# A fused attention and feed-forward layer: the causal triangles added to the scores by TensorE instead of multiplied into the weights by VectorE

## The chip, the cores and the metric

One Trainium2 chip; the program runs on 8 NeuronCores, each with one of the 8 sequences of the batch, with the same weights and without communication between cores. The time is device microseconds of the slowest core. Before the change it was 2825.03 us, the median of three runs (2822.97 to 2827.07). The engines are named as in the profile: PE is TensorE's matmuls, PEld its weight loads, DVE VectorE, ACT ScalarE, POOL GpSimd, SP SyncE.

## The reference

For one sequence x of shape [2048, 2048], a layer of attention and a feed-forward layer, each behind a layer norm and with a residual:

```python
q = rope(rmsnorm((ln(x) @ wq).reshape(s, 16, 128)))           # 16 heads of 128
latent = ln(x) @ w_kv_down                                     # [2048, 512]
v = latent @ wv
k = rmsnorm(concat(rope(latent @ w_k_rope), latent @ w_k_nope))
scores = einsum('qd,kd->qk', q, k) / sqrt(128)                 # per head
scores = where(tril, scores, finfo.min)                        # causal
attn = softmax(scores)
x = x + (attn @ v) @ wo
h = einsum('sd,fd->sf', ln(x), W1)                             # 8192 wide
a = gelu(clip(round(h / 0.1), -32768, 32767) * 0.1)
x = x + einsum('sf,df->sd', a, W2)
```

What matters here is `tril`: a key may weigh on a query only if it does not come after it.

## The kernel before

Each engine has one queue of instructions, written out by hand in program order, and engines wait for one another on semaphores. The program has three parts. In the first, the first projections are made. In the second, the attention, 294 numbered slots run one after the other. In the third, the rest of the output projection and the feed-forward layer run as dense streams of 128x512 matmuls.

**The attention.** Keys and queries are cut into blocks of 128. A unit is one head and one pair of query blocks (2qq and 2qq + 1, 256 queries); there are 4 groups of 4 heads and 8 pairs, 128 units. A unit has 2qq + 2 key blocks, so units are 16 to 2 tiles long, and in each group the long ones come first and the short ones last. All tiles stand in one list, `TILES`, and a slot n takes four of them:

- PE makes the scores of slot n (`score`, L1326 and L1329): keys are the stationary operand, 256 queries stream, and the result goes to one of two PSUM pairs `sp`, 128 keys on the partitions by 4 x 256 queries.
- ACT takes the exponential of the whole 128x1024 block to `pt` in bf16 (L1162). No maximum is subtracted; a fixed bias `nb` bounds it.
- PE weighs the values with `pt` two slots later (`weigh`, L1358), 129 columns each, since a column of ones beside the values gives the denominator. The sums of one unit stand in PSUM bank 4.
- DVE ends a unit (`av_out`, L908 and L912): reciprocal, product, and the result to `avt`. PE then transposes `avt` (L1291) and DVE copies that back (L893).

Between scores and weighing PE has pieces of the projections of the next group (Q with L1234, K with L1255, V with L1261, and in the last group the output projection with L1271) and transposes of finished tokens (L1286), all of it placed by the tables `PIECES` and `T_AT`. Their evacuation goes through ACT (L1121, L1125), DVE (L836, L838, rope L850 to L854, norm L861 and L863, copies L872, L884, L888) and POOL (L676 and its own rope and norm). All transposes go through PSUM bank 7, so that each waits until the copy of the one before has freed it (`s_TE`).

**The causal part.** Only the last two key blocks of a unit touch the diagonal (`is_diag`). For block 2qq all 256 queries are computed, and the first 128 columns hold a triangle. For block 2qq + 1 only the second 128 queries are computed (`half_only`, L1326), and they hold a triangle. So there are two triangles to a unit. In the program before, DVE multiplies both with one instruction over 2 x 128 columns of `pt`, by the 0/1 triangle `tri` (`mask`, L921); it waits for the exponential (`s_exp`), and PE's weighing of this half slot waits for it (`s_msk`). In DVE's queue `mask(n - 1)` stands in slot n behind `av_out` and ahead of the copies of V, the norm, the copies of the transposes and the reduction.

Of the kernel before, what the change touches and what calls it, by code (L numbers as in the profile page):

```python
# [42 lines left out]
NSLOT = 288  # L43
# [29 lines left out]
def is_diag(n4):  # L73
    g, qq, hh, kt, first, final = TILES[n4]
    return kt >= 2 * qq


HALF_MASK = [is_diag(2 * h) for h in range(2 * NSLOT)]
MASK_UPTO = [sum(HALF_MASK[:h + 1]) for h in range(2 * NSLOT)]
STARTS = [TILES[2 * h][4] for h in range(2 * NSLOT)]  # L80
ENDS = {}
for _u, _h in UEND.items():
# [257 lines left out]
def build_nc():  # L340
# [63 lines left out]
    ident = sb("ident", [128], BF16, MISC)  # L404
    tri = sb("tri", [128], BF16, MISC + 256)
# [33 lines left out]
    def view(ap, off, dims):  # L439
        return bass.AP(ap.tensor, ap.offset + off, [[ap.ap[0][0], 128]] + dims)  # L440
# [11 lines left out]
    with contextlib.ExitStack() as stk:  # L452
# [7 lines left out]
        def sem(name):  # L460
            return stk.enter_context(nc.semaphore(name))
# [56 lines left out]

        s_S = sem("s_S")
        s_exp = sem("s_exp")  # L520
        s_msk = sem("s_msk")
        s_av = sem("s_av")
        s_avE = sem("s_avE")

# [86 lines left out]
        def gpsimd_prog(g):  # L611
# [11 lines left out]
            for f in range(16):  # L623
# [2 lines left out]
            g.memset(half, -0.5)  # L626
            g.memset(posh, 0.5)
            g.memset(ident, 1.0)
            g.memset(tri, 1.0).then_inc(s_fill, 1)
            g.wait_ge(s_fill, 1)  # L630
            g.affine_select(ident, ident, pattern=[[-1, 128]], compare_op=OP.is_equal, fill=0.0,
                            base=0, channel_multiplier=1)
            g.affine_select(tri, tri, pattern=[[1, 128]], compare_op=OP.is_ge, fill=0.0,
                            base=0, channel_multiplier=-1).then_inc(s_cst, 1)
            def ln_pow(k):
                g.wait_ge(s_st, k + 1)
# [121 lines left out]
        def vector_prog(v):  # L758
# [153 lines left out]
                v.tensor_tensor(avt[u % 4], view(bank[4], 0, [[129, 2], [1, 128]]),  # L912
                                view(rl, 0, [[1, 2], [0, 128]]), OP.mult).then_inc(s_avE, 1)

            def mask(n):
                for h in (2 * n, 2 * n + 1):
                    if HALF_MASK[h]:
                        blk = view(pt[n % 3], 128, [[128, 2], [1, 128]]) if h % 2 == 0 else \
                            view(pt[n % 3], 512, [[256, 2], [1, 128]])
                        v.wait_ge(s_exp, n + 1)  # L920
                        v.tensor_tensor(blk, blk, view(tri, 0, [[0, 2], [1, 128]]), OP.mult  # L921
                                        ).then_inc(s_msk, 1)

            def wo_add(wi, src, ready):
                i, dq = wi // 4, wi % 4
                xs = xd[xd_of(i)][:, 512 * dq:512 * dq + 512]
# [91 lines left out]
            for n in range(0, END):  # L1018
# [2 lines left out]
                    av_out(ENDS[2 * a - 1])  # L1021
                if 0 <= a < NSLOT and 2 * a in ENDS and kind_of(a) == "B":
                    av_out(ENDS[2 * a])
                if 1 <= n <= NSLOT:
                    mask(n - 1)
                for e in ENDED.get(n - 1, []):
                    if PROJ[e][0] == "V" and PROJ[e][3] >= 0:
                        v_copy(e)
# [166 lines left out]
        def tensor_prog(t):  # L1195
# [105 lines left out]
            def score(n):  # L1301
# [14 lines left out]
                for p in range(4):  # L1316
                    g, qq, hh, kt, first, final = TILES[4 * n + p]
                    if hh == 0 and first:
                        t.wait_ge(s_TE, max(t_of("Q", g, 2 * qq), t_of("Q", g, 2 * qq + 1)) + 1)
                    if hh == 0 and qq == 7:  # L1320
                        t.wait_ge(s_TE, t_of("K", g, kt) + 1)
                    o = pair[n % 2]
                    key = kT[:, hh, kt * 128:(kt + 1) * 128]
                    if half_only(4 * n + p):
                        at = p_col(4 * n + p, 1)
                        mm = t.matmul(o[:, at:at + 128], key, q_block(4 * g + hh, 2 * qq + 1, 1),  # L1326
                                      start=True, stop=True)
                    else:
                        mm = t.matmul(o[:, p * 256:p * 256 + 256], key,  # L1329
                                      q_block(4 * g + hh, 2 * qq, 2), start=True, stop=True)  # L1330
                mm.then_inc(s_S, 1)

            def weigh(h):
                n = h // 2
                if HALF_MASK[h]:
                    t.wait_ge(s_msk, MASK_UPTO[h])
                else:
                    t.wait_ge(s_exp, n + 1)
                if h == 0:
                    t.wait_ge(s_cst, 2)  # L1340
                    kind, g, k, slot = PROJ[LAST_P0[4]]
# [221 lines left out]
```

## Time and profile before

| | value |
|---|---|
| median of 3 runs | 2825.03 us |
| the profiled execution | 2826.49 us, of which its span is 2824.9 us |
| spans of the eight cores | 2811.1 to 2824.9 us |
| PE busy | 2719.5 us, 96% of the span |
| DVE busy | 950.2 us, 34% |
| ACT busy | 696.8 us, 25% |
| POOL busy | 415.0 us, 15% |

The profile page is of core 0, the slowest. Its records lack some matmuls (16095 of them against 16384 weight loads), which shows as short idle times that are none; core 1 has all of them, and so rows on waits are taken from core 1. In the timeline a row merges several instructions of one kind: its first number is the start of the first, the second the time from there to the end of the last, and a bracket gives the idle time of the engine before it and who ended it. A matmul is listed with its whole latency; how far apart matmuls follow is read from the difference of the starts.

### The profile page before, as it was taken

What the parts mean: (1) busy time and instruction counts of PE and PEld (TensorE: products, weight loads), DVE (VectorE), ACT (ScalarE), POOL (GpSimd) and SP (SyncE); (2) the same over time, 40 slices, a digit from 0 to 9 for tenths busy, and PEclk for the clock granted to TensorE, in tenths of its full rate; (3) what the DMA queues carried; (4) which work ended last, traced back from release to release, by engine and by line L of the source; (5) the groups of instructions that cost most, each with busy time, mean ns of one, the idle gap of its engine ahead of it and who ended that gap; (6) DMA issues with size and microseconds to landing.
All of it is one profiled execution on the core that took longest, in us unless ns stands there. A gap on an engine that the chain in (4) does not pass through costs nothing.

```text
span 2824.9 us, 45839 instructions; the slowest of 8 cores (2811.1 to 2824.9 us)
## 1 busy us (share of the span) xinstructions
PE 2719.5 (96%) x16095; PEld 1422.9 (50%) x16384; DVE 950.2 (34%) x2205; ACT 696.8 (25%) x886; POOL 415.0 (15%) x723
## 2 busy tenths in 40 slices
PE   6899999899899999999999999999999999999999
PEld 5656666566565444444444444444444444444444
DVE  5765665756445543330002331002331001332000
ACT  3546666666552111110001110000111000111000
POOL 2555564746310000000000000000000000000000
PEclk9999999999999999999999999999999999999999
DMA  9138987898955739765665455665545665545662
GB/s 226 61 76 113 106 113 106 107 118 118 153 148 157 212 120 252 209 194 181 183 180 170 151 159 176 196 185 165 155 150 166 200 194 171 152 154 166 184 194 89
DMA packets 114619, 445.63 MB, mean 158 GB/s; under 512 B 13792, under 2 KB 20192, under 8 KB 106208
## 3 DMA queue, kind: packets, MB, share of 16 engines
q1 hardware_dynamic: 90432, 335.72, 38.1%
q0 software_dynamic: 14752, 90.19, 22.9%
q10 hardware_dynamic: 9216, 16.78, 1.9%
q8 instruction: 141, 2.31, 0.4%
q14 instruction: 78, 0.64, 0.1%
HBM read 499.25 MB, written 100.66 MB: 212 GB/s over the span
## 4 chain that ended last, share of the span: by engine, by line
PE 91%; issue 2%; DVE 2%; DVEq 1%; POOL 1%; ACT 1%; DMA 0%; POOLq 0%; ACTq 0%
PE b L1491 16%; PE sp L1491 16%; PE b L1463 16%; PE sp L1463 16%; PE b L1234 6%; PE sp L1443 5%; PE b L1358 4%; PE sp L1329 3%; PE b L1271 2%; PE b L1227 1%; PE b L1261 1%; PE b L1255 1%; PE b L1286 1%; PE sp L1227 1%; POOL rs L676 1%
## 5 line engine op out<-in xcount | busy, mean ns | idle before, releaser
L1175 ACT ACTIVATE act<-t 128x512 bf16<-128x512 f32 x256 | 161.1, 629 | 1382.2 <-DVE t L1074 1382.2
L1491 PE MATMUL b<-wr,act 128*128 128x512 bf16 x2008 | 441.2, 379 | 2.1
L1491 PE MATMUL sp<-wr,act 128*128 128x512 bf16 x2008 | 441.2, 379 | 2.1
L1463 PE MATMUL sp<-ln2T,wr 128*128 128x512 bf16 x2006 | 440.3, 379 | 2.2
L1463 PE MATMUL b<-ln2T,wr 128*128 128x512 bf16 x2006 | 440.1, 379 | 2.2
L1162 ACT ACTIVATE pt<-sp,nb 128x1024 bf16<-128x1024 f32 (+2 forms) x288 | 306.5, 1067 | 234.2 <-PE sp L1329 214.0
L1491 PEld LDWEIGHTS b<-wr,act 128*128 128x128 bf16 x2048 | 200.4, 98 | 241.6
L1463 PEld LDWEIGHTS b<-ln2T,wr 128*128 128x128 bf16 x2048 | 200.4, 98 | 241.6
L1491 PEld LDWEIGHTS sp<-wr,act 128*128 128x128 bf16 x2048 | 200.4, 98 | 241.6
L1463 PEld LDWEIGHTS sp<-ln2T,wr 128*128 128x128 bf16 x2048 | 200.3, 98 | 241.4
L1358 PE MATMUL b<-vt,pt 128*128 128x129 bf16 x2176 | 176.2, 222 | 16.2 <-DVE avt L912 14.7
L1358 PEld LDWEIGHTS b<-vt,pt 128*128 128x128 bf16 x2176 | 148.0, 99 | 85.5 <-issue 28.1
L1069 DVE TENSOR_SCALAR t<-b 128x512 f32<-128x512 f32 x128 | 88.5, 692 | 278.4 <-PE b L1463 278.4
L1069 DVE TENSOR_SCALAR t<-sp 128x512 f32<-128x512 f32 x128 | 88.6, 692 | 275.4 <-PE sp L1463 275.4
L676 POOL TENSOR_TENSOR rs<-se,half 128x4 f32<-128x4 f32 x128 | 139.6, 1091 | 239.8 <-DVE se L838 239.8
L1091 DVE TENSOR_TENSOR xr<-sp,xr 128x512 f32<-128x512 f32 x32 | 22.1, 692 | 418.8 <-PE sp L1491 418.8
L1091 DVE TENSOR_TENSOR xr<-b,xr 128x512 f32<-128x512 f32 x32 | 22.0, 691 | 419.0 <-PE b L1491 418.9
L1234 PE MATMUL b<-wqa,lb 128*128 128x512 bf16 x602 | 149.1, 382 | 6.0 <-DVE vt L872 2.2
L1074 DVE TENSOR_SCALAR t<-t 128x512 f32<-128x512 f32 x256 | 109.5, 428 | 43.1 <-issue 43.0
L1329 PE MATMUL sp<-qT,kT 128*128 128x256 bf16 x768 | 120.7, 274 | 0.0
L836 DVE TENSOR_REDUCE ss<-sqf 128x4 f32<-128x512 f32 x128 | 86.7, 678 | 17.4 <-ACT sqf L1121 17.2
L1234 PEld LDWEIGHTS b<-wqa,lb 128*128 128x128 bf16 x640 | 60.6, 99 | 60.6 <-issue 8.7
(157 smaller groups left out, 2282.2 us busy)
## 6 DMA issues: line engine op xcount, KB each, us to landing
wr<-w1b SPq DMA_DIRECT2D x256, 512.0 KB, 4.1
wr<-w2b SPq DMA_DIRECT2D x256, 512.0 KB, 4.3
w1b<-w1p POOLq DMA_DIRECT2D x64, 512.0 KB, 13.9
w2b<-w2p POOLq DMA_DIRECT2D x64, 512.0 KB, 9.0
xa<-x SPq DMA_DIRECT2D x16, 1024.0 KB, 9.6
xd<-x SPq DMA_DIRECT2D x16, 1024.0 KB, 8.3
x2s<-xd SPq DMA_DIRECT2D x16, 1024.0 KB, 4.4
xr<-x2s SPq DMA_DIRECT2D x64, 256.0 KB, 4.9
```

The costliest lines, as they stand in the source:

```text
L676: g.tensor_tensor(rs[m % 4], se[m % 4], half, OP.pow).then_inc(s_rs, 1)
L836: v.tensor_reduce(ss[m % 4], sqf, axis=AX, op=OP.add).then_inc(s_sq, 1)
L1069: v.tensor_scalar(t1[k % 2], bank[4 * (tb % 2) + fc % 4], M32, -M32, OP.add, OP.add).then_inc(s_f1a, 1)
L1074: v.tensor_scalar(t2[k % 2], t1[k % 2], 32767.0, -32768.0, OP.min, OP.max).then_inc(s_f1b, 1)
L1162: s.activation(pt[n % 3][:, lo:hi], pair[n % 2][:, lo:hi], AF.Exp, bias=nb, scale=ROOT_DK).then_inc(s_exp, 1)
L1175: s.activation(act[:, fc, :], t2[fc % 2], AF.Gelu_apprx_tanh, scale=0.1).then_inc(s_gel, 1)
L1234: return t.matmul(bank[BANK[e]], lb[:, tc, dc, :], (wqb if g == 1 else wqa)[:, dc, :], start=(dc == 0), stop=(dc == 15))
L1329: mm = t.matmul(o[:, p * 256:p * 256 + 256], key, q_block(4 * g + hh, 2 * qq, 2), start=True, stop=True)
L1358: mm = t.matmul(bank[4][:, qc * 129:qc * 129 + 129], pt[n % 3][:, at:at + 128], vt[:, kt, hh, :], start=(first and qc == qcs[0]), stop=(fi ...
L1443: mm = t.matmul(bank[wi % 4], q_block(h, c, 1), wo_of(dq, h), start=(h == 0), stop=(h == 15))
L1463: mm = t.matmul(bank[4 * (tb % 2) + fc % 4], wt[:, dc * 128:(dc + 1) * 128], ln2T[:, dc, (3 - tb) * 512:(4 - tb) * 512], start=(dc == 0), ...
L1491: return t.matmul(bank[b0 + tcl], act[:, fc, tcl * 128:(tcl + 1) * 128], wt[:, fs * 512:(fs + 1) * 512], start=(fc == 0), stop=(fc == 63))
```

## The change

The triangle `tri` now holds 0.0 where a key may weigh and -1e30 elsewhere. After the score matmul of a tile with a triangle, PE adds a second matmul into the same 128 columns of PSUM: stationary operand the identity, streaming operand `tri`, 128 columns, without clearing the sum. The exponential then gives 0 there. `mask`, its semaphore and PE's wait for it go; PE's weighing waits for the exponential alone.

```diff
--- before.py
+++ after.py
@@ -75,8 +75,6 @@
     return kt >= 2 * qq
 
 
-HALF_MASK = [is_diag(2 * h) for h in range(2 * NSLOT)]
-MASK_UPTO = [sum(HALF_MASK[:h + 1]) for h in range(2 * NSLOT)]
 STARTS = [TILES[2 * h][4] for h in range(2 * NSLOT)]
 ENDS = {}
 for _u, _h in UEND.items():
@@ -518,7 +516,6 @@
 
         s_S = sem("s_S")
         s_exp = sem("s_exp")
-        s_msk = sem("s_msk")
         s_av = sem("s_av")
         s_avE = sem("s_avE")
 
@@ -626,11 +623,11 @@
             g.memset(half, -0.5)
             g.memset(posh, 0.5)
             g.memset(ident, 1.0)
-            g.memset(tri, 1.0).then_inc(s_fill, 1)
+            g.memset(tri, 0.0).then_inc(s_fill, 1)
             g.wait_ge(s_fill, 1)
             g.affine_select(ident, ident, pattern=[[-1, 128]], compare_op=OP.is_equal, fill=0.0,
                             base=0, channel_multiplier=1)
-            g.affine_select(tri, tri, pattern=[[1, 128]], compare_op=OP.is_ge, fill=0.0,
+            g.affine_select(tri, tri, pattern=[[1, 128]], compare_op=OP.is_ge, fill=-1.0e30,
                             base=0, channel_multiplier=-1).then_inc(s_cst, 1)
             def ln_pow(k):
                 g.wait_ge(s_st, k + 1)
@@ -912,15 +909,6 @@
                 v.tensor_tensor(avt[u % 4], view(bank[4], 0, [[129, 2], [1, 128]]),
                                 view(rl, 0, [[1, 2], [0, 128]]), OP.mult).then_inc(s_avE, 1)
 
-            def mask(n):
-                for h in (2 * n, 2 * n + 1):
-                    if HALF_MASK[h]:
-                        blk = view(pt[n % 3], 128, [[128, 2], [1, 128]]) if h % 2 == 0 else \
-                            view(pt[n % 3], 512, [[256, 2], [1, 128]])
-                        v.wait_ge(s_exp, n + 1)
-                        v.tensor_tensor(blk, blk, view(tri, 0, [[0, 2], [1, 128]]), OP.mult
-                                        ).then_inc(s_msk, 1)
-
             def wo_add(wi, src, ready):
                 i, dq = wi // 4, wi % 4
                 xs = xd[xd_of(i)][:, 512 * dq:512 * dq + 512]
@@ -1021,8 +1009,6 @@
                     av_out(ENDS[2 * a - 1])
                 if 0 <= a < NSLOT and 2 * a in ENDS and kind_of(a) == "B":
                     av_out(ENDS[2 * a])
-                if 1 <= n <= NSLOT:
-                    mask(n - 1)
                 for e in ENDED.get(n - 1, []):
                     if PROJ[e][0] == "V" and PROJ[e][3] >= 0:
                         v_copy(e)
@@ -1323,19 +1309,21 @@
                     key = kT[:, hh, kt * 128:(kt + 1) * 128]
                     if half_only(4 * n + p):
                         at = p_col(4 * n + p, 1)
-                        mm = t.matmul(o[:, at:at + 128], key, q_block(4 * g + hh, 2 * qq + 1, 1),
-                                      start=True, stop=True)
+                        t.matmul(o[:, at:at + 128], key, q_block(4 * g + hh, 2 * qq + 1, 1),
+                                 start=True, stop=False)
+                        mm = t.matmul(o[:, at:at + 128], ident, tri, start=False, stop=True)
                     else:
+                        diag = is_diag(4 * n + p)
                         mm = t.matmul(o[:, p * 256:p * 256 + 256], key,
-                                      q_block(4 * g + hh, 2 * qq, 2), start=True, stop=True)
+                                      q_block(4 * g + hh, 2 * qq, 2), start=True, stop=not diag)
+                        if diag:
+                            mm = t.matmul(o[:, p * 256:p * 256 + 128], ident, tri,
+                                          start=False, stop=True)
                 mm.then_inc(s_S, 1)
 
             def weigh(h):
                 n = h // 2
-                if HALF_MASK[h]:
-                    t.wait_ge(s_msk, MASK_UPTO[h])
-                else:
-                    t.wait_ge(s_exp, n + 1)
+                t.wait_ge(s_exp, n + 1)
                 if h == 0:
                     t.wait_ge(s_cst, 2)
                     kind, g, k, slot = PROJ[LAST_P0[4]]
```

By the list of tiles PE gets 256 matmuls of 128 columns with their weight loads (two to each of 128 units), and DVE loses 128 instructions.

On PE, this is a slot near the end of the second group, where units have four tiles. The line numbers of the scores are L1326 (128 queries) and L1329 (256 queries) before, and L1312 and L1317 after; L1314 and L1320 are the two new calls. Before:

```order
L1358 MATMUL b<-vt,pt_113 128x129 x7
L1326 MATMUL sp<-qT,kT 128x128
L1329 MATMUL sp<-qT,kT 128x256 x2
L1326 MATMUL sp<-qT,kT 128x128
L1286 MATMUL b<-ident,tok_120 128x128 x4
L1261 MATMUL b<-wv,latT 128x512 x4
L1291 MATMUL b<-ident,avt_114 128x128 x2
```

After:

```order
L1346 MATMUL b<-vt,pt_113 128x129 x7
L1312 MATMUL sp<-qT,kT 128x128
L1314 MATMUL sp<-tri,ident 128x128
L1317 MATMUL sp<-qT,kT 128x256
L1320 MATMUL sp<-tri,ident 128x128
L1317 MATMUL sp<-qT,kT 128x256
L1320 MATMUL sp<-tri,ident 128x128
L1312 MATMUL sp<-qT,kT 128x128
L1314 MATMUL sp<-tri,ident 128x128
L1272 MATMUL b<-ident,tok_120 128x128 x4
L1247 MATMUL b<-wv,latT 128x512 x4
L1277 MATMUL b<-ident,avt_114 128x128 x2
```

Four matmuls have come in between the scores and the transposes; everything else stands as it stood.

On DVE, the same place: the end of a unit (L908 and L912), and the copy of K's transposes (L888), for which PE's transposes of `avt` wait. Before:

```order
L908 RECIPROCAL rl<-b 128x2
L912 TENSOR_TENSOR avt_116<-b,rl 128x256
L921 TENSOR_TENSOR pt_112<-pt_112,tri 128x256
L921 TENSOR_TENSOR pt_112<-pt_112,tri 128x2x128
L888 TENSOR_SCALAR kT<-b,kwc 128x4x128
L893 COPY qT<-b 128x2x256
```

After:

```order
L905 RECIPROCAL rl<-b 128x2
L909 TENSOR_TENSOR avt_116<-b,rl 128x256
L885 TENSOR_SCALAR kT<-b,kwc 128x4x128
L890 COPY qT<-b 128x2x256
```

The two products between the end of the unit and the copy have gone. ACT and POOL keep their order.

## Rows read from the trace of the kernel before

**Rows 1.** Spans of two cores: us, then mean granted TensorE clock

```profile
core 0: 2824.9 us, clock 0.992
core 1: 2811.1 us, clock 0.996
```

**Rows 2.** Windows of core 1: stretch, length, busy us (count) per engine, PEclk, DMA

```profile
215.00:877.00 662.00, 621.07 (x5514) 413.62 (x5513) 400.50 (x1137) 408.94 (x488) 305.14 (x513) 0.99 0.85 124
877.00:2811.00 1934.00, 1930.83 (x9089) 880.97 (x9086) 414.05 (x726) 187.62 (x269) 18.18 (x34) 1.00 0.56 175
```

**Rows 3.** Waits of PE, core 1, 215 to 877: us, times, longest

```profile
PE b L1358 <- DVE avt L912: 15.2, 20, 2.2
PE b L1291 <- DVE kT L888: 5.8, 6, 1.5
```

**Rows 4.** Line L921 (the products), core 1: durations min/median/max, idle before

```profile
L921 DVE TENSOR_TENSOR pt<-pt,tri x128: 273/286/1028, 225.5 to 866.6; 128x256 bf16<-128x256 bf16 x128
...
  ACT pt L1162: 38.5, 31
```

**Rows 5.** Timeline of core 1, PE, from 539.5

```profile
539.58 0.22 PE L1326 MATMUL sp<-qT,kT 128*128 128x128 bf16 x1
539.64 0.38 PE L1329 MATMUL sp<-qT,kT 128*128 128x256 bf16 x2
539.86 0.22 PE L1326 MATMUL sp<-qT,kT 128*128 128x128 bf16 x1
539.91 0.39 PE L1286 MATMUL b<-ident,tok 128*128 128x128 bf16 x4
```

**Rows 6.** Timeline of core 1, DVE and PE, from 540.8

```profile
540.83 1.23 DVE L921 TENSOR_TENSOR pt<-pt,tri 128x256 bf16<-128x256 bf16 x2
541.98 0.47 DVE L888 TENSOR_SCALAR kT<-b,kwc 128x512 bf16<-128x512 bf16 x1
542.70 0.38 PE L1291 MATMUL b<-ident,avt 128*128 128x128 bf16 x4 [1.54 <-DVE kT L888]
```

**Rows 7.** The first and the last of nine such places, core 1, DVE and PE

```profile
373.73 0.62 DVE L921 TENSOR_TENSOR pt<-pt,tri 128x256 bf16<-128x256 bf16 x2
374.27 0.47 DVE L888 TENSOR_SCALAR kT<-b,kwc 128x512 bf16<-128x512 bf16 x1
375.00 0.38 PE L1291 MATMUL b<-ident,avt 128*128 128x128 bf16 x4 [0.58 <-DVE kT L888]
...
866.38 0.48 DVE L921 TENSOR_TENSOR pt<-pt,tri 128x256 bf16<-128x256 bf16 x2
866.78 0.68 DVE L930 TENSOR_TENSOR xd<-b,xd 128x512 f32<-128x512 f32 x1
868.96 0.33 PE L1358 MATMUL b<-vt,pt 128*128 128x129 bf16 x3 [1.38 <-DVE avt L912]
```

**Rows 8.** A unit's end without a product in front, core 1, from 548.2

```profile
548.28 0.17 DVE L908 RECIPROCAL rl<-b 128x2 f32<-128x2 f32 x1 [1.16 <-PE b L1358]
...
549.09 0.48 PE L1358 MATMUL b<-vt,pt 128*128 128x129 bf16 x3 [0.92 <-DVE avt L912]
```

**Rows 9.** A wait behind POOL's root, core 1, from 482.5

```profile
482.51 1.17 POOL L676 TENSOR_TENSOR rs<-se,half 128x4 f32<-128x4 f32 x1 [2.63 <-DVE se L838]
...
483.83 0.44 DVE L861 TENSOR_TENSOR tok<-rt,rs 128x128 bf16<-128x128 f32 x1 [0.41 <-POOL rs L676]
...
485.74 0.38 PE L1291 MATMUL b<-ident,avt 128*128 128x128 bf16 x4 [2.05 <-DVE qT L884]
```

**Rows 10.** Exponentials back to back, core 1, ACT, from 736.9

```profile
736.93 8.50 ACT L1162 ACTIVATE pt<-sp,nb 128x1024 bf16<-128x1024 f32 x8 [0.26 <-PE sp L1329]
```

**Rows 11.** Windows 715 to 760 of core 0, then core 1

```profile
715.00:760.00 45.00, 33.99 (x314) 25.19 (x314) 19.71 (x56) 24.04 (x26) 16.58 (x32) 0.86 1.07 153
...
715.00:760.00 45.00, 35.51 (x358) 26.35 (x356) 17.30 (x45) 25.20 (x24) 10.83 (x21) 0.96 1.05 153
```

**Rows 12.** The page's group of weight loads of L1358: busy us, mean ns

```profile
L1358 PEld LDWEIGHTS b<-vt,pt 128*128 128x128 bf16 x2176 | 148.0, 99 | 85.5 <-issue 28.1
```

## The prediction

> **What bounds the kernel now.** I first read the spans and clocks of the cores: core 1 ends 13.8 us before core 0 with a granted clock of 0.996 against 0.992 [rows 1]. Then the windows: the attention takes 662 us on core 1, and in it PE is busy 621 us, DVE 400 and ACT 409; behind it come 1934 us in which PE is busy for all but 3 us at a clock of 1.00 [rows 2]. The last part touches nothing of the change, and PE is full there, so whatever the attention gains or loses reaches the end one to one. In the attention PE is the bound too, but with holes. The waits of PE are 16 groups that sum to 39.8 us; the largest is the first weighing of a unit, which waits for the evacuation of bank 4 (15.2 us), then the transposes of `avt` behind the copy of K (5.8) [rows 3]. So the sum has two sides: what PE gets to do, at full price except where it would have waited, and how much of the 39.8 us the products of DVE cause.
>
> **What is added on PE.** 256 matmuls of 128 columns. Their price is a distance of starts: a 128-query score starts at 539.58 and the next matmul at 539.64, another at 539.86 with the next at 539.91; four transposes with the identity as one operand last 0.39 us, one alone as long as the score's 0.22, so (0.39 - 0.22) / 3 = 0.057 apart [rows 5]. That is 0.05 to 0.06 us each, with a weight load between each two; I take 0.056. 256 x 0.056 = 14.3 us. The sum into columns just written is not in these rows; the pieces, four matmuls into the same bank, follow as closely as their columns allow, so I add nothing for it. The bounds: nothing below 0.05 (12.8 us), and above by what a lone 128-query score lasts from start to end, 0.22 us, which would be 56 us and which nothing in the rows comes near.
>
> The Trainium skill, "TensorE: Matmul & The Clock Gate", section "Back-to-back issue gap", gives some 81 ns per matmul at 128 columns for streams in which each has its own weight load, and this would make 20.7 us of the 14.3. The trace does not agree: with a weight load each, the transposes follow at 0.057 us [rows 5]. I keep the rows' figure.
>
> **What hides some of it.** (a) From about 730 to 756 ACT is the bound: eight exponentials of 128x1024 run back to back in 8.50 us [rows 10], and PE waits for them. This zone has five units of 16 tiles, ten added matmuls, 0.6 us. (b) PE's waits for a chain that was started earlier shrink by what PE does in the meantime. After the products are gone some 33 us of waits are left. About half are of the form of [rows 8]: PE weighs the last tile of a unit, DVE takes the reciprocal and product at once, and PE, which has nothing else in its order, waits 0.92 us. Nothing is hidden there, as PE itself starts the chain. The other half, some twelve waits, stand behind a chain of ACT, DVE and POOL as in [rows 9], two slots long or more. An average slot gets 256/288 = 0.9 added matmuls, so two or three to a chain, 12 x 2.5 x 0.056 = 1.7 us; with the short units, where a slot has up to four, I take 2.0 us (bounds 0 and 4).
>
> **What goes on DVE.** 128 products, median 0.286 us, up to 1.03 in places, and 38.5 us in which DVE stood idle in front of them for ACT [rows 4]. Of DVE's own 400 us some 128 x 0.286 = 37 go, or a little more, but DVE is not the bound; what counts is what a product pushes back on the way to a wait of PE. PE's wait for the product itself is in none of the 16 groups. Read from the trace: at 540.83 two products stand in front of the copy of K (L888), which starts at 541.98, and PE waits 1.54 us for it: 1.15 us are theirs, and the transposes that it copies had ended at 540.30 [rows 5, 6]. There are nine such places on core 1, the first with 374.27 - 373.73 = 0.54 of a wait of 0.58, the last with 866.78 - 866.38 = 0.40 of 1.38 [rows 7]. The nine sum to 6.2 us, each capped by its wait. Four or five more have the product ahead of a reduction that also waits for ACT, and bring about 0.1 each; together 6.8 us. Bounds: 0, if in each place the next thing in line ends as late, and 13, a third of all waits.
>
> Where a product stands in a chain with POOL's root it brings nothing: in [rows 9] one stood ahead of L861, and behind it DVE was idle for 0.41 us more until the root was there. Nor does it bring anything in [rows 8]. So most of the 38.5 us of idle time before products never reached PE.
>
> **What the removed wait lets through.** Weighing now waits for the exponential alone. It stands two slots behind it and was not late before, so this is 0. The exponential of a slot starts later by its added matmuls, 0.06 to 0.22 us; outside of the zone in (a) ACT sat idle before it anyway. 0.
>
> **The clock.** In 715 to 760 core 0 has 0.86 and core 1 0.96 [rows 11]; of the two levels, 1.2 and 2.4 GHz, core 0 thus had the lower one for 28% of these 45 us, and lost 0.14 x 45 = 6.3 us to core 1's 1.8. Over the whole span 0.008 x 2824.9 = 22.6 us against 0.004 x 2811.1 = 11.2: the clock is 11.4 of the 13.8 us between the two cores [rows 1]. The drops follow clusters of waits at the ends of the groups, where five of the nine places lie. With shorter waits and more matmuls one or the other drop should go. I take 1.0 us for the slowest core (bounds -3 and 11).
>
> **Sum.** 14.3 - 0.6 - 2.0 - 6.8 - 1.0 = +3.9 us. The profiled execution took 2826.5 us, so 2830.4; it lies 1.5 us above the median of the runs, and on that scale I forecast 2829 us. Its own range, from the products' part between 4 and 9 and the hidden part between 0 and 4, is 2825 to 2834.
>
> **Rivals.**
> (1) The relief is not delivered: what follows a product in DVE's queue meets the next obstacle (ACT's exponential in the same slot, POOL, the transposes' bank), and PE waits as long as before. The place is the copies L872 and L888 at the groups' ends. For it speaks that DVE is free for 38.5 us before products already; against it, that in [rows 6, 7] the copy starts the moment the product ends. Then 14.3 - 0.6 - 1.0 = +12.7 at most, 2838 us. It decides the sign of what can be measured once less than 5 of the 6.8 us come. Slower.
> (2) An added matmul costs more than its columns, because the identity has to be loaded within 0.056 us between two key blocks, and a weight load is listed at 0.099 us [rows 12]. At 0.099 each, 25.3 us instead of 14.3: +14.9, 2840 us. The scores of 128 queries, which also have a load on each side, speak against it [rows 5].
> (3) The products cost twice what I read, since delays add up over DVE, POOL and PE through several slots: 13.6 instead of 6.8, so -2.9, 2822 us. The 38.5 us of idle time speak for it, the POOL chains against.
> (4) The clock decides: if the shorter clusters keep the slowest core at the upper level as long as core 1, 11.4 us come back instead of 1.0. 14.3 - 0.6 - 2.0 - 6.8 - 11.4 = -6.5, 2818.5 us. All eight cores would have to do so; the turnaround waits of [rows 8], which stay, speak against it.
>
> **Chances.** A difference of under 0.2%, 5.65 us, can't be told from none here. Forecast 0.64, rival 1 0.15, rival 2 0.04, rival 3 0.10, rival 4 0.07. Slower by over 0.2% (from 2830.7): both first rivals, 0.19, and the upper third of the forecast, 0.20: 0.39. Faster (under 2819.4): most of rival 4 and a little of rival 3, 0.08. Within: 0.53. The range reaches to 2820 below, which leaves out most of rival 4, and to 2838 above, which leaves out rival 2 and half of rival 1.
>
> **What would show it.** In the profile after: the 256 new matmuls with the next start 0.05 to 0.06 us on (rival 2: 0.08 or more). The attention of core 1 some 4 us longer, the last part 1934 us as before. The waits of PE down from 39.8 to about 31 us; the six waits of transposes for L888 should fall most, and the wait for L912 by about 3 of its 15.2 us. If the waits stay at 38 or more, rival 1 holds; if they fall under 26, rival 3. If the granted clocks of the cores rise to 0.996 throughout, it is rival 4. The forecast is wrong if the waits fall as said and the time does not follow, or if a wait appears that is not there now, above all of ACT's exponential for scores.

## The result and the profile after

The changed kernel takes 2831.2 us (median of 22 runs) against 2826.5 us for the kernel before (22 runs on the same chip). The ratio is 1.0019, 95% interval 1.0011 to 1.0026: 5.4 us slower (3 to 7), where 3.9 had been forecast. Some executions of any eight-core program here are disturbed by a lower clock on one die; they count in these two medians and are left out of all that follows.

The views are those of before; first the spans and clocks of cores 0 and 1 (against [rows 1]):

```profile
core 0: 2829.3 us, clock 0.993
core 1: 2817.7 us, clock 0.996
```

The windows of core 1, whose attention now begins at 211.4 us (stretch, length, busy us and count of PE, PEld, DVE, ACT, POOL, then PEclk and DMA; against [rows 2]):

```profile
211.00:883.00 672.00, 634.18 (x5770) 428.93 (x5769) 367.65 (x1009) 410.33 (x490) 303.55 (x514) 0.99 0.79 122
883.00:2811.00 1928.00, 1928.00 (x9077) 879.90 (x9075) 411.32 (x722) 188.10 (x269) 18.19 (x34) 1.00 0.56 175
```

The last part is as it was: PE full, clock 1.00. From the first score to the last weighing matmul core 1 took 661.7 us before and takes 671.6 now; of the eight cores the mean went from 669.3 to 673.7. DVE has lost 33 of its 400 us and is no nearer to the bound.

The waits of PE in the attention of core 1 (engine, line, what released it: us, times, longest; against [rows 3]). L1346 is the weighing matmul that was L1358, L909 the scaling that was L912, L885 the copy of K that was L888, L1277 the transposes of `avt`, L1247 the projection of V, L1320 an added matmul:

```profile
PE b L1346 <- DVE avt L909: 12.8, 18, 1.2
PE b L1247 <- issue: 4.8, 2, 4.6
PE b L1272 <- DVE kT L885: 3.2, 2, 1.7
PE b L1277 <- DVE kT L885: 2.9, 3, 1.2
...
PE sp L1320 <- issue: 1.9, 1, 1.9
```

Two things are to be seen. The waits that end on DVE fell: 15.2 to 12.8 us at the end of a unit, and 5.8 to 2.9 at the transposes of `avt` behind the copy of K. All waits with a releaser went from 38.7 to 27.7 us on this core. And there are now two large rows that say "issue": PE stood still, once for 4.6 us, and the profile shows nothing that it waited for. On this core such stalls were 1.1 us before and are 9.1 now.

The place of [rows 5, 6], where two products had stood in front of the copy of K. The timeline of core 1 after (start, us, engine, line, operation; DVE's copy among PE's rows):

```profile
542.26 0.22 PE L1312 MATMUL sp<-qT,kT 128*128 128x128 bf16 x1
542.32 0.22 PE L1314 MATMUL sp<-tri,ident 128*128 128x128 bf16 x1
542.37 0.27 PE L1317 MATMUL sp<-qT,kT 128*128 128x256 bf16 x1
542.48 0.22 PE L1320 MATMUL sp<-tri,ident 128*128 128x128 bf16 x1
542.54 0.27 PE L1317 MATMUL sp<-qT,kT 128*128 128x256 bf16 x1
...
543.04 1.03 PE L1247 MATMUL b<-wv,latT 128*128 128x512 bf16 x4
...
543.38 0.48 DVE L885 TENSOR_SCALAR kT<-b,kwc 128x512 bf16<-128x512 bf16 x1
...
544.12 0.38 PE L1277 MATMUL b<-ident,avt 128*128 128x128 bf16 x4
```

Each added matmul has the next start 0.05 to 0.06 us behind its own, although it adds into columns that were just written. The copy of K starts 0.34 us after the projection of V, where it had started 1.84 us after it, and the wait of 1.54 us for it is gone altogether. I had counted 1.15 for the two products directly in front. The other 0.35 is DVE's backlog: before, products also stood at 536.85 and 538.79, and everything behind them came late. (In e1 below, which drops the products and adds no matmul, the copy also starts 0.34 us after the projection.)

### The profile page after: what moved, and what is told of

The parts are those of the page before. It is cut to its first block, busy times and chain, and to the rows that moved or that the text cites. A ratio compares the mean times of both kernels' runs of the same rounds, so it can differ in the third digit from the quotient of the medians.

```text
span 2829.3 us, 46385 instructions; the slowest of 8 cores (2815.4 to 2829.3 us)
## 1 busy us (share of the span) xinstructions
PE 2745.2 (97%) x16640; PEld 1436.3 (51%) x16640; DVE 917.0 (32%) x2077; ACT 696.7 (25%) x886; POOL 413.2 (15%) x723
## 4 chain that ended last, share of the span: by engine, by line
PE 93%; issue 2%; DVE 2%; POOL 1%; DVEq 1%; ACT 0%; DMA 0%; POOLq 0%; ACTq 0%
PE b L1479 16%; PE sp L1479 16%; PE b L1451 16%; PE sp L1451 16%; PE b L1220 6%; PE sp L1431 5%; PE b L1346 4%; PE sp L1317 4%; PE b L1257 2%; PE b L1247 1%; PE b L1241 1%; PE b L1213 1%; PE b L1272 1%; PE sp L1213 1%; POOL rs L673 1%
## 5 line engine op out<-in xcount | busy, mean ns | idle before, releaser
L1346 PE MATMUL b<-vt,pt 128*128 128x129 bf16 x2176 | 175.8, 222 | 22.9 <-DVE avt L909 12.8
L1346 PEld LDWEIGHTS b<-vt,pt 128*128 128x128 bf16 x2176 | 148.0, 98 | 88.5 <-issue 31.2
L1220 PE MATMUL b<-wqa,lb 128*128 128x512 bf16 x640 | 157.7, 383 | 0.8 <-DVE vt L869 0.5
L1317 PE MATMUL sp<-qT,kT 128*128 128x256 bf16 x768 | 124.6, 274 | 0.0
L1431 PE MATMUL sp<-lb,qT 128*128 128x512 bf16 x396 | 90.9, 379 | 0.0
```

Source lines behind the costliest of these rows:

```text
L1220: return t.matmul(bank[BANK[e]], lb[:, tc, dc, :], (wqb if g == 1 else wqa)[:, dc, :], start=(dc == 0), stop=(dc == 15))
L1317: mm = t.matmul(o[:, p * 256:p * 256 + 256], key, q_block(4 * g + hh, 2 * qq, 2), start=True, stop=not diag)
L1346: mm = t.matmul(bank[4][:, qc * 129:qc * 129 + 129], pt[n % 3][:, at:at + 128], vt[:, kt, hh, :], start=(first and qc == qcs[0]), stop=(fi ...
L1431: mm = t.matmul(bank[wi % 4], q_block(h, c, 1), wo_of(dq, h), start=(h == 0), stop=(h == 15))
```

## The experiments

**How they are measured.** The time is that of the slowest of eight cores, and the cores scatter by 10 us around each other. So beside the ratio I use the mean core: the mean span of all eight cores over the compared runs. Its standard error is 0.3 to 0.8 us for most kernels, so a difference of two is good to 1 to 2 us at 95%. The profiled run of each kernel gives three more numbers, each the mean of eight cores: PE's waits with a releaser, its stalls without one ("issue" rows), and the length of the attention. For the first measurement of the changed kernel the cores of its partner are not on record, so its difference stays blank. All runs in one table:

| kernel | ratio to before (95%) | mean core minus before, us | waits with releaser | stalls without | attention |
|---|---|---|---|---|---|
| before | 1 | 0 | 38.0 | 5.8 | 669.3 |
| before again (e9) | 1.0003 (0.9993-1.0013) | +0.5 | 37.7 | 7.9 | 670.8 |
| after | 1.0019 (1.0011-1.0026) | | 27.2 | 9.6 | 673.7 |
| after again (e10) | 1.0009 (0.9991-1.0026) | +5.8 | 27.5 | 12.0 | 675.5 |
| e1 no products, nothing added | 0.9983 (0.9969-0.9997) | -6.8 | 30.2 | 9.7 | 662.6 |
| e2 both | 1.0047 (1.0032-1.0062) | +12.5 | 33.6 | 11.0 | 683.0 |
| e3 added twice | 1.0068 (1.0048-1.0088) | +18.8 | 27.1 | 12.5 | 691.6 |
| e4 product later | 1.0001 (0.9992-1.0011) | +0.9 | 37.7 | 6.8 | 671.6 |
| e5 before, few copies | 0.9946 (0.9926-0.9967) | -9.1 | 38.7 | 0.8 | 660.9 |
| e6 after, few copies | 0.9958 (0.9938-0.9978) | -7.6 | 28.6 | 0.5 | 661.6 |
| e7 mixture, pairs 0-1 | 0.9993 (0.9974-1.0012) | -2.1 | 29.3 | 11.4 | 667.2 |
| e8 mixture, pairs 0-2 | 0.9985 (0.9965-1.0004) | -3.4 | 30.1 | 8.2 | 665.7 |
| e11 fewer copies in attention | 1.028 (1.0265-1.0295) | | 50.5 | 3.8 | 683.0 |
| e12 the same with a gap | 0.9982 (0.9971-0.9994) | -5.3 | 30.8 | 6.1 | 664.1 |

### The two halves of the change: e1 and e2

e1 drops the products and adds nothing, so the triangles are not applied at all:

```
-                if 1 <= n <= NSLOT:
-                    mask(n - 1)
...
-                if HALF_MASK[h]:
-                    t.wait_ge(s_msk, MASK_UPTO[h])
-                else:
-                    t.wait_ge(s_exp, n + 1)
+                t.wait_ge(s_exp, n + 1)
```

> The kernel before with DVE's 128 products left out and nothing in their place: the future keys of the diagonal blocks keep their weights, so the triangle is missing from the result. It prices the removed half of the change alone. Theory A (the ledger of the prediction): the products cost 6.8 us on PE's path, so 2825 - 7 = 2818 us, ratio 0.9975, and PE's waits on other engines fall from 38 to 31 us. Theory B (from the changed kernel's trace, where these waits fell from a mean of 38.0 us to 27.2): most of the 10.8 us are the products', only about 2 of them are hidden matmuls, so the ratio is 0.997 or less (-9 to -10 us). Theory C (the products pushed nothing back, the waits of the changed kernel fell because PE arrived later): within 2 us of the kernel before.

e2 is the changed kernel with DVE's products kept, by `ident` in place of `tri`, so that all their time and waits are there:

```
+                        v.tensor_tensor(blk, blk, view(ident, 0, [[0, 2], [1, 128]]), OP.mult
```

> PE adds the triangles as in the changed kernel, and DVE still makes its 128 products at their old place, with the identity as factor in place of the triangle, so that the weights off the diagonal of the two blocks are lost. It prices the added half of the change alone. Theory A: 14.3 us of matmuls less 2.6 hidden in waits, less another 1 or 2 since the waits are longer here: +10 to +12 us, ratio 1.0037. Theory B (256 more matmuls also bring more stalls of PE for which nothing in the trace is to blame; these went from a mean of 5.8 to 9.6 us in the changed kernel): +13 to +16 us, ratio 1.005. Either way the result of this run and of the one without products should add to the +5.3 us of the change if the two halves don't touch each other.

Measured: -6.8 us and +12.5 us of mean core, the first as theory A had it, the second between A and B. The sum of 5.7 is the whole change (+5.8, each of the three good to some 1.6 us). So the halves hardly hide each other. The waits of PE in e1, core 1:

```profile
PE b L1353 <- DVE avt L912: 13.8, 20, 1.2
PE b L1259 <- issue: 3.7, 2, 3.5
...
PE b L1289 <- DVE kT L888: 1.8, 2, 1.0
```

Without the products 7.8 us of listed waits go in the mean of the cores (38.0 to 30.2), a little more than the 6.8 forecast; the wait behind the copy of K falls from 5.8 to 1.8 on core 1. That settles rival 1 (no relief) and rival 3 (13.6 us) for this term. The matmuls added beside kept products fill another 4.4 us of waits (38.0 to 33.6), where I had 2.6. But in both kernels the stalls without a releaser are up, by 3.9 and 5.2 us. In e1 PE has no instruction more than before, so the number of instructions alone is not the cause. Shorter waits of 7.8 us less 3.9 us of new stalls would make the attention 3.9 us shorter; in the profile of e1 it is 6.7 us shorter, as its cores also lost 2.8 us less to the lower clock (7.9 before, 5.1 in e1), which may in part be chance.

### The price of one added matmul: e3

```
+                        t.matmul(o[:, at:at + 128], ident, tri, start=False, stop=False)
                         mm = t.matmul(o[:, at:at + 128], ident, tri, start=False, stop=True)
```

> The changed kernel with each triangle added twice (512 matmuls with the identity in place of 256; the weights come out the same). It gives the price of the next 256 matmuls once the waits on DVE are as short as in the changed kernel. Theory A: 14.3 us less about 1.5 hidden: +12.8 us over the changed kernel, +18 over the kernel before, ratio 1.0065. Theory B: the stalls without a releaser grow again by 3 to 4 us: +22 over the kernel before, ratio 1.008. If a second sum into the same columns had to wait for the first, the next start would lie more than 0.056 us on, and the total would be above both.

The second 256 matmuls cost 18.8 - 5.8 = 13.0 us of mean core, or 14.4 against the mean core of the first measurement of the changed kernel (2837.7 and 2823.3 us): 0.051 to 0.056 each, where the starts lie 0.056 apart. The total is that of theory A. Rival 2, at 0.099 us each, is out. So is, by the number, the 81 ns that the Trainium skill gives for a matmul of 128 columns with its own weight load ("TensorE: Matmul & The Clock Gate", section "Back-to-back issue gap"): it would have made 20.7 us of these.

### Is it the place in the queue: e4

e4 keeps the products and only moves them in DVE's program, behind the copies of the transposes of the same slot:

```
-                if 1 <= n <= NSLOT:
-                    mask(n - 1)
                 for e in ENDED.get(n - 1, []):
...
+                if 1 <= n <= NSLOT:
+                    mask(n - 1)
```

> The kernel before with one thing moved: in DVE's queue the product of slot n - 1 stands behind the copies of the slot's transposes, no longer ahead of the copies of V, the norms and these copies. Nothing is added on PE. Theory A and B: the nine waits of the prediction (6.2 us) have the product ahead of a copy, and go; the weighing, which stands a slot later, doesn't yet wait for the product: -5 to -8 us, ratio 0.9977, which would beat the kernel before and the changed one. Rival: the product, being later, makes PE's weighing wait, or pushes the reduction back by as much as it pushed the copies: within 2 us of the kernel before.

No gain: ratio 1.0001, where I had expected 5 to 8 us and only the rival had none. The waits of PE in it, core 1, beside [rows 3]:

```profile
PE b L1358 <- DVE avt L912: 17.1, 22, 1.7
PE b L1291 <- DVE kT L888: 4.2, 5, 0.9
```

The wait for the copy of K fell from 5.8 to 4.2, and the one at the end of a unit rose from 15.2 to 17.1. In sum the waits with a releaser stay (38.0 and 37.7 us in the mean). At this place in the queue the product's time moves to the next in line.

### What the stalls without a releaser are: e5 and e6

The largest such stall on core 0 of the changed kernel, in the timeline (a bracket gives the idle time before and its cause). First the rows of POOL and PE:

```profile
314.45 0.60 POOL L616 DMA_DIRECT2D w1b<-w1p  x1
...
314.99 0.22 PE L1346 MATMUL b<-vt,pt 128*128 128x129 bf16 x1
318.86 0.55 PE L1346 MATMUL b<-vt,pt 128*128 128x129 bf16 x5 [3.65 <-issue]
```

Then the DMA queues in 315.0 to 318.8 (queue, kind: packets, MB, share of 16 engines):

```profile
q0 software_dynamic: 32, 0.52, 116.8%
q8 instruction: 1, 0.02, 2.1%
```

PE stops in the middle of eight like matmuls. POOL has just issued one of its copies of the feed-forward weights to bfloat16 (w1p to w1b, 512 KB, the kernel issues 104 of them during attention). In the gap one packet of 16384 bytes runs on the instruction queue, from 316.59 to 317.84, and 1.0 us after its end PE goes on. The three other stalls of over 2 us without a releaser on this core look the same. So do all the others: over all kernels of the table and all their cores there are 310 stalls without a releaser of more than 1 us (up to 5.8 us), and every one ends 2.2 to 3.7 us after the start of such a packet. Of the 150 waits of more than 1 us that do have a releaser, in the kernels before and after, only 14 end in that distance of one. There are some 51 of these packets in the attention of a core, and their number goes with PE's instructions (50 in the kernel before, 52 after, 54 with the triangles added twice).

The Trainium skill says that each engine's instructions are refilled in blocks of 16 KiB over a DMA queue and that crossing a boundary is "mostly hidden" ("Runtime: NRT & Kernel Launch", section "Instruction fetch mechanics"). The size agrees with the packets here. "Mostly hidden" agrees for most of the 51, and not for the few behind which PE stands still (seven stalls on this core, 13.5 us).

So e5 (from the kernel before) and e6 (from the changed one) shrink the copies, all but two; they are issued as often as before. The feed-forward part then reads tile 0 for every tile, so these two do not compute the layer:

```
+                w = 2048 if j == 0 else 64
-                g.dma_start(out=dst[j], in_=src[j]).then_inc(d_c[k // 8], 16)
+                g.dma_start(out=dst[j][:, 0:w], in_=src[j][:, 0:w]).then_inc(d_c[k // 8], 16)
```

> The kernel before with the copies of the feed-forward weights to bfloat16 left out: of the 128 transfers of w1p and w2p only the two of tile 0 are whole, the others move 64 of 2048 columns, and every later load of a weight tile reads tile 0 (a part of the computation is changed). Meant as the partner of the same edit on the kernel after. What it asks: PE's stalls in attention that have no releaser (5.8 us before and 9.6 us after, means of eight cores) end some 2.5 us after a 16 KB packet of the instruction queue was started. Theory, that these packets are slowed by the traffic of the weight copies: the stalls of the kernel before fall from 5.8 to under 3 us, the attention gets 3 to 5 us shorter, time ratio about 0.9985. Rival, that the stalls have nothing to do with the traffic: they stay at 5 to 7 us, ratio 1.000 within 0.0005. The time after attention may move as well, by its loads, which is read apart.

> The changed kernel with the same edit as e5_before_few_casts (the weight copies all but left out, a part of the computation is changed). Theory of slowed instruction packets: the stalls without a releaser fall from 9.6 to under 3 us, and the attention of this kernel is then no more than about 1 to 1.5 us longer than that of its partner (669.3 - 5.8 = 663.5 us against 673.7 - 9.6 = 664.1 us, and 0.4 us of clock), where the kernels as they are stand 4.4 us apart. Rival, that the stalls come with the instructions and not with the traffic: they stay at 8 to 10 us and the two partners stay 4 to 5 us apart. Third, that the 3.8 us between 5.8 and 9.6 are scatter of single profiles: the partners' medians stand 4 to 5 us apart whatever the stalls in these two profiles are.

Windows of core 1, e5 and then e6; the last two numbers are the DMA share and GB/s, 0.85 and 124 in [rows 2]:

```profile
215.00:877.00 662.00, 623.88 (x5521) 415.04 (x5519) 400.00 (x1136) 407.45 (x484) 306.19 (x510) 0.99 0.26 47
```

```profile
215.00:877.00 662.00, 632.55 (x5769) 428.48 (x5769) 367.02 (x1009) 409.02 (x487) 305.31 (x513) 0.99 0.26 46
```

The result is clear. The stalls without a releaser are gone in both (0.8 and 0.5 us), the eight cores agree (attention 660.8 to 661.2 us, and 661.4 to 661.9), and the two kernels stand 0.7 us apart in attention (1.5 in mean core, 0.9 in the medians), not 4.4 to 4.7. The theory of stalls by traffic had said at most 1 to 1.5. So most of what the change costs, it costs only while the copies run. They cost the kernel before 8.4 us of attention, and the changed one 12.1.

The pair also shows what the copies do to the packets. A packet's place can be told by how many matmuls of the attention had started when it did. In e5 the same packet of the row starts at the same matmul on every core, within 2 in the mean. In the kernel before, on the six cores whose records are whole, it starts 37 matmuls later in the mean, and those behind the stalls of over 1 us start 68 to 109 later. In the changed kernel, against e6, it is 32 matmuls in the mean and 70 to 100 at the stalls. (Single packets come as late without a stall.) The packets themselves hardly last longer (median 1.11 us before, 0.99 in e5). So with the copies running the packets start late, and PE stops only behind late ones.

The undisturbed pair also measures the change itself. On core 1 the listed waits go from 38.2 to 28.7 us:

```profile
PE b L1359 <- DVE avt L913: 15.3, 20, 2.2
PE b L1292 <- DVE kT L889: 5.9, 6, 1.6
...
PE b L1262 <- issue: 0.2, 1, 0.2
```

```profile
PE b L1347 <- DVE avt L910: 13.2, 19, 1.2
PE b L1278 <- DVE kT L886: 2.9, 3, 1.2
...
PE b L1248 <- issue: 0.2, 1, 0.2
```

That is 9.5 us, but 14.3 us were added and the attention grew by only 0.7 in the mean, so 13.6 us were saved. The difference lies in how the list counts. It begins a wait where the last matmul's recorded time ends, and that is 0.22 us after its start when the next could have come 0.056 after it. Taken from start to start, less the columns at 2.4 GHz, PE's lost time on core 1 falls from 76.2 to 63.0 us, of which 1.7 are time at the lower clock, and 3.4 of the 13.2 us are gaps of 0.2 to 0.5 us, of which the list has next to nothing.

The same count tells the two halves apart with the copies running. With the stalls without a releaser and the time at the lower clock taken out, in the mean of the six cores with whole records, PE loses 71.6 us before, 63.8 in e1, 65.9 in e2 and 57.8 after. So the products had caused 7.8 us, and 5.7 us of the added matmuls vanish in gaps; together 13.5 of the 13.8 of the whole change.

### Where the relief lies: e7 and e8

A mixture: PE adds the triangle only in the units of query pairs 0 and 1 (e8: 0 to 2), DVE multiplies elsewhere, with a second stored triangle `neg`:

```
+def on_pe(n4):
+    return is_diag(n4) and TILES[n4][1] <= 1
-HALF_MASK = [is_diag(2 * h) for h in range(2 * NSLOT)]
+HALF_MASK = [is_diag(2 * h) and not on_pe(2 * h) for h in range(2 * NSLOT)]
...
+                    if pe:
+                        mm = t.matmul(o[:, at:at + 128], ident, neg, start=False, stop=True)
```

> A mixture: TensorE adds the triangle only in the units of the query pairs 0 and 1 (32 of 128 units, 64 added matmuls of 128 columns), VectorE multiplies P in all others, from a second stored triangle. The nine places at which the weighing matmuls waited for a product in the kernel before lie in the short units at the ends of the head groups. Theory, that the relief is local to these places: 64 x 0.056 = 3.6 us added, partly inside waits, 5 to 6 us of waits gone, so 1.5 to 3 us faster than before, ratio 0.9990 to 0.9995. Rival, that the relief comes from VectorE's lighter load everywhere (22 chains of reciprocal and scaling at the ends of units): only a quarter of 7.8 us, 2 us, comes back, and the ratio is 1.0005.

> The same mixture with the query pairs 0 to 2 on TensorE (48 of 128 units, 96 added matmuls, 5.4 us). Theory of local relief: 1.8 us of matmuls more than in e7_short_units and at most 1 us of waits less, so ratio 0.9993 to 1.0000, not better than e7_short_units. Rival of relief everywhere: three eighths of 7.8 us, 2.9 us, back against 5.4 us added, ratio 1.0009.

With a quarter of the products moved, the waits with a releaser are at 29.3 us: 8.7 of the 10.8 us that the whole change brings. Most of the relief is local to the short units at the group ends, as the nine places of [rows 7] had it: the other 192 added matmuls, 10.8 us of PE, bring the last 2.1 us of it. In time e7 is 2.1 us and e8 3.4 us of mean core faster than before (each give or take 1.4), while both ratios have 1 in their interval. Which of the two is better is not settled; that e8 would not be was my expectation, and its lower stalls (8.2 against 11.4 in one profile each) may be chance.

### Scatter, and what the stalls depend on: e9 and e10

> The kernel before, unchanged, for a second profile and a second time. Theory, that waits for a releaser hide waits for instruction packets, so that a kernel with 38 us of such waits shows fewer stalls without a releaser than one with 27 to 30 us: attention 668 to 671 us, stalls without a releaser 5 to 7.5 us (mean of eight cores), as in the first profile (5.8) and in e4_product_late (6.8). Rival, that 5.8 was a lucky profile: 8 to 10 us.

> The changed kernel, unchanged, for a second profile and a second time: ratio 1.001 to 1.003. Theory of the hidden instruction packets: stalls without a releaser 8.5 to 11 us, waits with one 27 us, attention 672 to 676 us. Rival (scatter of single profiles): 5 to 8 us.

The second measurement of the changed kernel has a ratio whose interval includes 1 (0.9991 to 1.0026); its mean core is 5.8 us longer, give or take 1.7, so the change does cost time. The second profiles give 7.9 us of stalls for before and 12.0 for after, each 2 us above the first. The difference, 3.8 and 4.1, stayed; 7.9 is between what the theory and its rival had said, and 12.0 above both, so single values scatter by about 2 us. Over the table, the three profiles with 37 us or more of waits and all copies running have 5.8 to 7.9 us of stalls, and the seven with 34 or less 8.2 to 12.5 (e11 and e12, with fewer copies, are left aside). This fits the idea that late instructions arrive unnoticed while PE waits for something else anyway, so that a kernel with less to wait for sees more of them. It also fits that the packets are no later in the changed kernel (32 matmuls against 37). No run isolates it, and it stays open.

### Fewer copies at a time: e11 and e12

Both are e8 with the copies spread anew; nothing of the computation is left out. e11:

```
-    if (_s % 12 in (1, 3, 6, 8, 10) and _s < 194) or (_s >= 222 and _s % 3 == 0):
+    if _s % 4 == 1:
...
-                g.wait_ge(s_w, 2 + 3 * j)
+                g.wait_ge(s_w, 2 + 2 * j)
```

> The mixture of e8_units_to_2 with the copies of the feed-forward weights spread thinner: one in every fourth slot of attention (73 in place of 102 there), and the others in the feed-forward part, one for every second weight tile in place of every third. The whole computation is done. Theory, that the weight copies cost attention its stalls without a releaser and part of its clock (8.4 us in the kernel before, 12.1 us in the changed one, by the pairs with and without them): with 29% fewer, 2.5 to 4 us less than e8_units_to_2, so ratio 0.996 to 0.998, attention 661 to 664 us. Rival, that what counts is whether a copy is under way at all and not how many: no gain, ratio 0.9985. Risk on the other side: the feed-forward part, 1934.6 us in every run so far, gets longer when copies come every 7.5 us there and its loads fall behind.

It is 2.8% slower, by more than the risk that I had named. Waits of PE, core 0, first in the attention and then behind it, and the window in which the remaining copies run:

```profile
PE b L1303 <- DVE ln2T L909: 21.1, 1, 21.1
...
PE sp L1473 <- DMA wr<-w1b: 16.8, 14, 2.3
PE b L1501 <- DMA wr<-w2b: 15.8, 4, 13.2
```

```profile
1100.00:1400.00 300.00, 258.42 (x1148) 113.60 (x1169) 63.20 (x112) 34.00 (x54) 18.00 (x37) 0.97 0.99 198
```

Behind attention a copy every 7.5 us takes the DMA engines to a share of 0.99, the weight tiles come late and the part takes 1998 us in place of 1934.6. In the attention a load of x for the residual came 22 us late, where copies now ran beside the 8 MB of wo (e12, which leaves them out there, has no such wait). The stalls without a releaser did fall, to 3.8 us.

e12 keeps the gap in slots 194 to 221 and the old pace behind attention, and moves only 17 copies:

```
+    if _s % 3 == 0 and not 194 <= _s < 222:
```

> The mixture of e8_units_to_2 with 87 weight copies in the slots of attention in place of 104, none in slots 194 to 221 as in the kernel before, and the others in the feed-forward part at the kernel's own pace of one for every third weight tile. The whole computation is done. Theory, that the copies cost attention its stalls without a releaser: 8.2 us of them in e8_units_to_2, 3.8 us in e11_fewer_casts_in_attention with 29% fewer copies; with 16% fewer 5 to 7 us, so 1 to 3 us less than e8_units_to_2, attention 663 to 665 us, ratio 0.9975 to 0.9985. The two costs of e11_fewer_casts_in_attention (a load of x 22 us late where copies ran beside the loads of wo, and 64 us in the feed-forward part, which took 1934.6 us everywhere else) should both be gone: feed-forward part 1934.6 us again. Rival, that any added copy in the feed-forward part makes its loads late: it stays above 1940 us.

Ratio 0.9982 (0.9971 to 0.9994), mean core -5.3 us: the first version here that does the whole computation and beats both kernels by more than its interval. That the 17 copies do this is not shown by time: e8 has 0.9985 and -3.4 us, and the two intervals overlap. Stalls 6.1 us, attention 664.1, and the feed-forward part 1934.6 us again on every core, although its copies take the DMA share there to 0.92:

```profile
1100.00:1400.00 300.00, 300.00 (x1392) 135.98 (x1391) 57.02 (x100) 28.94 (x46) 13.84 (x28) 1.00 0.92 219
```

## Why the prediction came out near, step by step

**Added matmuls, +14.3.** Held: 0.05 to 0.06 between starts in the trace, 13.0 to 14.4 us for a second set of 256 in e3.

**What hides them (0.6 + 2.0) and what the products caused (6.8).** Together 9.4 us forecast, 13.6 measured with the copies out of the way. The mechanism held at the places that I had read (the copy behind the products, the short units, 2.9 us left of 5.8, the L912 wait down by 2.4 where I had said about 3). The sizes failed, and the larger miss is in what hides the matmuls. For the products I had 6.8 us and e1 shows 7.8: I counted for each place only the products directly in front, capped by the listed wait, and DVE's backlog from earlier products went as well. For matmuls that fill waits I had 2.6 us, where e2 shows 4.4 in the list and 5.7 from start to start, as the short gaps that the list leaves out hide matmuls too. The 0.6 us of the zone in which ACT is the bound is in this term, and no run isolates it. Rival 3, twice the products' part, was too much, but pointed the right way.

**The clock, -1.0.** This step missed. The granted clock of the mean core is 0.9950 before (0.9949 in other sets of runs) and 0.9948 after; times the span that is at most 0.6 us more lost, not 1.0 less. The copies have more to do with it than the waits: without them it is 0.9959 and 0.9958. Rival 4 is out.

**The wait removed and the later exponentials, 0.** Held: no wait of scores for an exponential appeared.

**Missing from the sum: the stalls without a releaser.** This is the step that failed most. I had seen "issue" rows on core 1 (1.1 us of the 39.8) and did not look at the other cores, where they came to up to 12.3 us (core 6). They were a term left at nothing, and grew by 3.8 us (4.1 in the second pair). I had written that the forecast would be wrong if the waits fell as said and the time did not follow. Just this came about: on core 1 the waits with a releaser fell from 38.7 to 27.7 us, further than forecast, all rows together only from 39.8 to 36.8 where I had said 31, and the time went up by 5.4 us instead of 3.9.

So the number was near by luck, because two errors cancel: 14.3 - 13.6 + 4 + 0.6 = +5.3 us. Rightly made, the sum would have had 4.2 us more relief, and 4 us of stalls, which the rows of core 1 (1.1 us of them) hardly announce.

## What to carry to other kernels

Moving work from an idle engine to the bound one pays only where the idle engine stands in the bound one's way: here 64 of 256 added matmuls brought four fifths of the relief in the list of waits. Read such places from start to start, since a list of waits leaves out gaps shorter than a matmul's latency, and look back past the last thing in the queue for backlog. Before summing, read the rows without a releaser on all cores, and look for a packet of the instruction queue beside them: here PE, which runs thousands of small instructions, stood still where such packets came late beside bulk copies, and part of the gain from shorter waits was lost again.

## What the runs showed of the hardware

The traffic of copies that nothing waits for costs the kernel before 9.1 us of mean core and the changed one 13.4 (5.8 + 7.6). With most of it gone the DMA share in attention falls from 0.85 to 0.26. The stalls of PE of more than 1 us without a releaser disappear with it. All 310 of them in the other kernels end 2.2 to 3.7 us after the start of a 16384-byte packet of the instruction queue, and beside the copies these packets start 32 to 37 matmuls later in PE's order than without them. That the late packet is what PE waits for is inferred from this and from e5 and e6; no run changed the packets alone.
